# Reset gate of a recurrence from scaled 16-bit parts, with the state's parts made half by half

## The diff under test

Reset now uses the same scheme as update: `u_rz` holds both gates' matrices in two fp16 parts with one common scale. The state is stored multiplied by 64 (`h64`), and its high, full and low parts are made for each half by VectorE; ScalarE makes none of them. Candidate products go through `k` outside and `m` inside. The reset and update matrices are loaded together ahead of the first inputs, into `u_raw`.

```diff
-            def gate_product(gate, parity, sl, m, k, rhs):
-
-                return pe.matmul(gate_steps(gate, parity, m)[:, sl], u[:, k, gate * D + m * P:gate * D + (m + 1) * P],
-                                 rhs, start=False, stop=(k == KC - 1), skip_group_check=True)
-
-            def update_product(parity, sl, m, k, part, state):
-
-                return pe.matmul(gate_steps(Z_GATE, parity, m)[:, sl], uz[:, part, k, m * P:(m + 1) * P], state[:, k, :],
+            def candidate_product(parity, sl, m, k):
+
+                return pe.matmul(gate_steps(H_GATE, parity, m)[:, sl], u_cand[:, k, m * P:(m + 1) * P], rh[:, k, :],
+                                 start=False, stop=(k == KC - 1), skip_group_check=True)
+
+            def gate_product(gate, parity, sl, m, k, part, state_part):
+
+                return pe.matmul(gate_steps(gate, parity, m)[:, sl],
+                                 u_rz[:, part, k, gate * D + m * P:gate * D + (m + 1) * P], state_part[:, k, :],
                                  start=False, stop=False, skip_group_check=True)
...
-                    h = [hT[:, k, bass.ds(t * B, B)] for k in range(KC)]
                     for k in range(KC):
-                        pe.wait_ge(s_h, t * KC + (k + 1))
+                        pe.wait_ge(s_h_high, t * KC + (k + 1) - KC)
+                        for gate, m in ((R_GATE, 0), (Z_GATE, 0), (Z_GATE, 1), (R_GATE, 1)):
+                            if k == 0 and (gate, m) == (R_GATE, 1):
+                                pe.wait_ge(s_cand, t * KC)
+                            for part in range(2):
+                                gate_product(gate, parity, sl, m, k, part, h_high)
+                    for k in range(KC):
+                        pe.wait_ge(s_h_low, t * KC + (k + 1) - KC)
                         for m in range(KC):
-                            if k == 0 and m == 1:
-                                pe.wait_ge(s_cand, t * KC + KC)
-                            last = gate_product(R_GATE, parity, sl, m, k, h[k])
+                            last = gate_product(R_GATE, parity, sl, m, k, 0, h_low)
                             if k == KC - 1:
                                 last.then_inc(s_rgate, 1)
-                    pe.wait_ge(s_h_high, t + 1)
-                    for part in range(2):
-                        for m in range(KC):
-                            for k in range(KC):
-                                update_product(parity, sl, m, k, part, h_high)
-                    pe.wait_ge(s_h_low, t + 1)
                     for m in range(KC):
                         for k in range(KC):
-                            last = update_product(parity, sl, m, k, 0, h_low)
+                            last = gate_product(Z_GATE, parity, sl, m, k, 0, h_low)
                     last.then_inc(s_zgate, 1)
...
-                    for m in range(KC):
-                        for k in range(KC):
-                            if m == 0:
-                                pe.wait_ge(s_rh, t * KC + (k + 1) - KC)
-                            last = gate_product(H_GATE, parity, sl, m, k, rh[:, k, :])
-                        last.then_inc(s_cgate, 1)
+                    for k in range(KC):
+                        pe.wait_ge(s_rh, t * KC + (k + 1) - KC)
+                        for m in range(KC):
+                            if k == 0 and m == 1:
+                                pe.wait_ge(s_r, t * KC)
+                            last = candidate_product(parity, sl, m, k)
+                            if k == KC - 1:
+                                last.then_inc(s_cgate, 1)
...
-            def state_high(t):
-
-                act.wait_ge(s_h, t * KC + 2 * KC)
-                act.activation(h_high[:], hT[:, :, bass.ds(t * B + B, B)], ACT.Copy, scale=STATE_SCALE).then_inc(s_h_high, 1)
...
-            def state_low(t):
-
-                dve.wait_ge(s_h_high, t + 2)
-                dve.scalar_tensor_tensor(h_low[:], hT[:, :, bass.ds(t * B + B, B)], STATE_SCALE, h_high[:],
-                                         ALU.mult, ALU.subtract).then_inc(s_h_low, 1)
+            def state_low(t, k):
+
+                dve.wait_ge(s_h, t * KC + (k + 1))
+                dve.tensor_tensor(h_low[:, k], state(t + 1)[:, k], h_high[:, k], ALU.subtract).then_inc(s_h_low, 1)
...
-                for k in range(KC):
-                    dve.wait_ge(s_cand, t * KC + (KC + k + 1))
-                    dve.tensor_tensor(zc[:, k, :], update[:, k, :], cand[:, k, :], ALU.mult).then_inc(s_zc, 1)
+                def weighed(k):
+                    dve.wait_ge(s_cand, t * KC + (k + 1))
+                    dve.scalar_tensor_tensor(zc[:, k, :], cand[:, k, :], STATE_SCALE, update[:, k, :], ALU.mult,
+                                             ALU.mult).then_inc(s_zc, 1)
+
+                def high(k):
                     dve.wait_ge(s_zc, t * KC + (k + 1) - KC)
-                    dve.tensor_tensor(h_new[:, k, :], zc[:, k, :], kept[:, k, :], ALU.subtract).then_inc(s_h, 1)
+                    if not last:
+                        dve.tensor_tensor(h_high[:, k], zc[:, k, :], kept[:, k, :], ALU.subtract).then_inc(s_h_high, 1)
+
+                def full(k):
+                    dve.tensor_tensor(state(t + 1)[:, k], zc[:, k, :], kept[:, k, :], ALU.subtract).then_inc(s_h, 1)
+
+                weighed(0)
+                high(0)
+                weighed(1)
+                full(0)
+                high(1)
+                full(1)
+                if not last:
+                    for k in range(KC):
+                        state_low(t, k)
...
-            dve.wait_ge(s_uz_raw, 16)
-            dve.tensor_reduce(z_range[:, 0:1], u[:, :, Z_GATE * D:(Z_GATE + 1) * D], mybir.AxisListType.XY, ALU.max,
-                              apply_absolute_value=True).then_inc(s_z_range, 1)
+            dve.wait_ge(s_urz_raw, 16)
+            dve.tensor_reduce(rz_range[:, 0:1], u_raw, mybir.AxisListType.XY, ALU.max,
+                              apply_absolute_value=True).then_inc(s_rz_range, 1)
```

More of the change, by code:

```diff
@@ L43 @@
 BIAS = 127
-UZ_TOP = 14
-UZ_FLOOR = BIAS - 40
+U_TOP = 14
+U_FLOOR = BIAS - 40
 STATE_BITS = 6
@@ L87, in adaln_attn_ffn_kernel @@
         sb("early_rows", [P, (TILES - TILES // 4) * D], F32, early)
-        uz = sb("uz", [P, 2, KC, D], F16, early)
+        u_rz = sb("u_rz", [P, 2, KC, 2 * D], F16, early)
         h_high = sb("h_high", [P, KC, B], F16, early)
         h_low = sb("h_low", [P, KC, B], F16, early)
-        z_range = sb("z_range", [P, 4], F32, early)
-        z_scale = sb("z_scale", [P, 3], F32, early)
+        rz_range = sb("rz_range", [P, 4], F32, early)
+        rz_scale = sb("rz_scale", [P, 3], F32, early)
         early.close()
@@ L96, in adaln_attn_ffn_kernel @@
         recurrence = ExitStack()
-        hT = sb("hT", [P, KC, (T + 1) * B], F32, recurrence)
+        h64 = sb("h64", [P, KC, (T + 1) * B], F32, recurrence)
         recurrence.close()
@@ L162, in adaln_attn_ffn_kernel @@
         w_raw, c_raw = raw[:, 0:KC], raw[:, KC:2 * KC]
+        u_raw = rows[:, 2 * KC * GATES * D:2 * KC * (GATES + 1) * D].rearrange("p (n c) -> p n c", n=KC)
         banks = [ctx.enter_context(nc.psum_tensor(f"bank{n}", [P, 512], F32)) for n in range(8)]
@@ L202, in adaln_attn_ffn_kernel @@
         s_hidden_split = sem("s_hidden_split")
[L204 to L208, removed]
+        s_urz_raw = sem("s_urz_raw")
+        s_rz_range = sem("s_rz_range")
+        s_rz_spread = sem("s_rz_spread")
+        s_rz_scale = sem("s_rz_scale")
+        s_u_rz = sem("s_u_rz")
         s_wz_hi = sem("s_wz_hi")
         s_wz_split = sem("s_wz_split")
-        s_z_term = sem("s_z_term")
         s_h_high = sem("s_h_high")
@@ L307, in hidden, with state @@
         def hidden(g):
-            return (hT[:, :, bass.ds(g * GCOLS + B, GCOLS)], *group(g))
+            return (h64[:, :, bass.ds(g * GCOLS + B, GCOLS)], *group(g))
+        def state(t):
+            return h64[:, :, bass.ds(t * B, B)]
         def expert_piece(n):
@@ L348, in _ @@
             sp.dma_start(stage[:, 1], xT_v[:, :, GCOLS:2 * GCOLS]).then_inc(s_stage[1], 16)
-            for gate in (R_GATE, H_GATE):
-                cols = slice(gate * D, (gate + 1) * D)
-                sp.dma_start(u[:, :, cols], u_in.rearrange(kview, p=P)[:, :, cols]).then_inc(s_u, 16)
+            sp.dma_start(u_cand[:], u_v[:, :, H_GATE * D:GATES * D]).then_inc(s_u, 16)
             sp.dma_start(wqvk[:], wqvk_in.rearrange(kview, p=P)).then_inc(s_wqvk, 16)
@@ L381, in _ @@
             sp.wait_ge(s_wr_split, 1)
-            sp.wait_ge(s_vterm, 1)
+            sp.wait_ge(s_u_rz, 2)
+            sp.wait_ge(s_vterm, GATES)
             x_v = x_in.rearrange("(j p) d -> p j d", p=P)
@@ L556, in _ @@
             act.wait_ge(s_zgate, 1)
[L557 to L560, removed]
+            act.activation(update[:], update_bank(0)[:, 0], ACT.Sigmoid, scale=rz_scale[:, 1:2]).then_inc(s_z, 1)
+            seed(1)
             def input_high(i, parity):
```

(116 more changed lines are left out.)

35 lines of the change are left out of this document (10 added, 25 removed).

## The program it belongs to

```python
def step(h, xs):
    xzt, xrt, xht = xs                      # x @ W_z, x @ W_r, x @ W
    z = sigmoid(xzt + h @ U_z + vz)         # vz = video @ C_z + b_z
    r = sigmoid(xrt + h @ U_r + vr)
    hh = tanh(xht + r * h @ U + vh)
    h_new = (1.0 - z) * h + z * hh
    return (h_new, h_new)
```

## Where the time went without the edit

| | us |
|---|---|
| median of 3 runs (lowest, highest) | 510.12 (509.8, 510.78) |
| the profiled execution, its time | 510.56 |
| the profiled execution, its span | 508.7 |
| TensorE matmul busy | 495.9 |
| VectorE busy | 342.7 |
| ScalarE busy | 205.5 |

### Its profile

The page is one execution under the profiler, slowest core; times in us unless marked ns, Lnnn a source line. Parts: engine busy times, 40 slices in busy tenths (PEclk is TensorE's granted clock), DMA queues, the critical chain, the costliest instruction groups (busy, mean ns, idle before and its releaser), DMA issues.

```text
span 508.7 us, 11988 instructions
## 1 busy us (share of the span) xinstructions
PE 495.9 (97%) x3767; PEld 436.6 (86%) x3767; DVE 342.7 (67%) x1027; ACT 205.5 (40%) x619; POOL 47.7 (9%) x78
## 2 busy tenths in 40 slices
PE   9999999999999999999999999987999999999996
PEld 5999999999999999986888988765888888888885
DVE  4677666667666766665776773797666766676665
ACT  4566666666666666554444342320111111111110
POOL 3000000000000000000010020233111111111110
PEclk9999999999999999999999999997999999999999
DMA  7461000101010000102000000000000000000000
GB/s 268 137 214 43 24 28 13 41 21 41 21 41 21 21 21 0 32 3 84 0 1 0 0 0 1 0 23 32 22 32 21 21 21 21 31 21 21 21 21 30
DMA packets 18501, 17.93 MB, mean 35 GB/s; under 512 B 2344, under 2 KB 17968, under 8 KB 18480
## 3 DMA queue, kind: packets, MB, share of 16 engines
q1 hardware_dynamic: 18480, 17.66, 10.7%
HBM read 13.33 MB, written 4.19 MB: 34 GB/s over the span
## 4 chain that ended last, share of the span: by engine, by line
PE 94%; DVE 2%; POOL 2%; ACT 1%; issue 1%; DVEq 0%; POOLq 0%; ACTq 0%
PE bank L1421 33%; PE bank L1178 22%; PE bank L1174 14%; PE bank L1296 5%; PE bank L1183 5%; PE bank L1369 3%; PE bank L1132 2%; PE bank L1359 1%; PE bank L1339 1%; POOL xl L465 1%; PE bank L1315 1%; PE bank L1238 1%; PE bank L1434 1%; PE bank L1350 1%; PE bank L1351 1%; PE bank L1331 1%
## 5 line engine op out<-in xcount | busy, mean ns | idle before, releaser
L1421 PE MATMUL bank<-we_hi,xh 128*128 128x512 f32 x256 | 103.4, 404 | 4.5 <-POOL xl L465 4.2
L1421 PE MATMUL bank<-we_lo,xh 128*128 128x512 f32 x256 | 102.2, 399 | 0.0
L1421 PE MATMUL bank<-we_hi,xl 128*128 128x512 f32 x256 | 102.0, 398 | 0.0
L1079 DVE SCALAR_TENSOR_TENSOR acc_b<-bank,coef,acc_b 128x256 f32<-128x256 f32 x120 | 56.8, 477 | 37.5 <-ACT acc_b L660 37.5
L1178 PE MATMUL bank<-rh,u 128*128 128x64 f32 x504 | 67.4, 277 | 0.2 <-DVE rh L864 0.2
L1178 PEld LDWEIGHTS bank<-rh,u 128*128 128x128 f32 x504 | 61.1, 190 | 2.9 <-DVE rh L864 0.4
L1178 PE MATMUL bank<-hT,u 128*128 (+1 forms) x504 | 63.1, 268 | 0.0
L1421 PEld LDWEIGHTS bank<-we_hi,xh 128*128 128x128 f32 x256 | 48.7, 190 | 16.7 <-POOL xl L465 4.6
L660 ACT COPY acc_b<-bank 128x256 f32<-128x256 f32 x32 | 11.7, 373 | 125.9 <-PE bank L1434 125.9
L1178 PEld LDWEIGHTS bank<-hT,u 128*128 128x128 f32 x504 | 62.0, 192 | 0.4
L1421 PEld LDWEIGHTS bank<-we_hi,xl 128*128 128x128 f32 x256 | 48.7, 190 | 11.8
(11 more groups left out here) (177 smaller groups left out, 771.5 us busy)
## 6 DMA issues: line engine op xcount, KB each, us to landing
stage<-in_xT SPq DMA_DIRECT2D x16, 256.0 KB, 2.5
rows<-in_x SPq DMA_DIRECT2D x4, 1024.0 KB, 6.8
out<-acc_a SPq DMA_DIRECT2D x32, 128.0 KB, 1.7
we_stage<-in_weT SPq DMA_DIRECT2D x8, 256.0 KB, 2.8
rows<-in_c SPq DMA_DIRECT2D x1, 768.0 KB, 4.3
u<-in_u SPq DMA_DIRECT2D x3, 256.0 KB, 6.3
rows<-in_w SPq DMA_DIRECT2D x2, 384.0 KB, 5.7
wqvk<-in_wqvk SPq DMA_DIRECT2D x1, 192.0 KB, 6.6
```

The lines of the kernel that those rows point to most:

```text
L1079: dve.scalar_tensor_tensor(odd_sum, pair[:, D:2 * D], coef[:, bass.ds(j * E + 2 * q + 1, 1)], odd_sum, ALU.mult, ALU.add).then_inc(s_pair_ ...
L1421: last = pe.matmul(banks[pair_banks[p][q]][:], x[:, p, k, :], w[:, k, cols], start=(n == 0), stop=(n == KC * SPLITS - 1))
```

## Expected

It took a step's floor as 3.42 us, unchanged, with a late low part adding 0.13: 6.5 us over 48 looped steps, nearly nothing over unrolled ones, some 1.5 us at the start. Forecast 518 us, range 511 to 525.

## Timing with the edit

New time over old: 1.0045, so close to no change.

The changed kernel takes 512.61 us (median of 5 runs, 511.73 to 513.38) where the kernel before takes 510.19 (509.8 to 510.78): 1.0045 of it, with an interval of 1.0031 to 1.006. It is slower by 2.4 us; 518 was forecast.

The account below looks back on a forecast made before the run.

Parts of the forecast that it names:

- the gain of TensorE's work: Recurrence: TensorE's work falls by some 0.4 us a step, 25 us over 63 steps, but the step's floor stays 3.42.
- the floor of a step: Recurrence step after the change: 1.01 + 0.66 + 0.83 + 0.92, again 3.42 us.
- 0.83 for the way through sigmoid and `rh`: Recurrence step: from first-half reset products through sigmoid and `rh` to the candidate, about 0.83 us in all.
- 0.92 for the candidate: Recurrence step: the last part of the 3.42 us floor, 0.92 us.
- the loop step of 3.55 us: Looped steps: each takes about 3.55 us, 0.13 more, 6.5 us over the 48 looped steps.
- 1.8 us behind the candidate's last pass: VectorE's halves: the second low part comes 1.8 us after the candidate, where 1.67 was wanted.
- the 0.14 us that a sum had waited: VectorE's halves: a sum waits 0.14 us more behind its product where the address moves with the loop; low waits so on full.
- nearly nothing over the unrolled ones: Unrolled recurrence steps: the change adds nearly nothing.
- Start: 1.5 us were forecast: Before the recurrence: both gates' matrices ahead of the first weights, longer range reduction and longer splits, some 1.5 us.
- 0.69 was forecast: Start: the range is reduced over twice the elements, 0.69 us more.

## Afterwards

### Why the prediction was wrong in size and right in direction

**Main cause.** The change took TensorE work out of a step that a way through ScalarE and VectorE then closes in the same 3.40 us. TensorE was busy 17.9 us less, and the 48 loop steps took 164.03 us where they took 163.99. Moving 0.36 us of TensorE's work a step out from ahead of the reset sums (update products behind, a second input piece ahead of the candidate) left the loop at 163.94. Shortening each reset sigmoid by 0.089 us made the kernel 4.5 us faster (4.35 over the recurrence in the traces). With that TensorE work moved, letting the reset products not wait for the low part of the state made it 6.4 us faster again (7.1 in the traces). The 2.4 us that were lost come from around the loop: a later first step (1.91 us in the one pair of profiles, where the start scatters by as much) and unrolled steps that had taken 3.30 or 3.16 us and take 3.40 now (+1.26 in sum over all unrolled steps).

**Right: the gain of TensorE's work would not be had.** The prediction had the floor of a step at 3.42 us, since all high products stand ahead of the reset sums and too little is left to cover the sigmoid and `rh`. A step measures 1.00 of input pieces, 0.67 of 16-bit products, 0.31 of sigmoid, 0.24 of `rh`, 0.06 between them and 1.10 to the end of the candidate's products, 3.38 in all, where the trace has 3.40 from one step's 16-bit products to the next's. The forecast split it otherwise, with 0.83 for the way through sigmoid and `rh` and 0.92 for the candidate, where this chain has 0.61 and 1.10. And the reason given for the floor is not what holds the step there. With the update gate's high products put behind the reset sums, and one of the input pieces behind the candidate put ahead of it, the step stayed at 3.40, because the way through the low part closes at 3.40 by itself. TensorE's order alone would close some 0.05 us sooner (estimate, from the 0.45 us that the low products take in the loop and 0.40 where nothing is waited for). That the two ways come out so near each other is chance.

**Wrong: the loop step of 3.55 us, because the low part was expected 1.8 us behind the candidate's last pass.** It is there 1.55 us behind (from 98.88, where the first input piece starts, to 100.43, where the second low part ends). The forecast charged the 0.14 us that a sum had waited behind the end of its product, for a loop address, to the new halves as well, and to the low part behind the full one. That wait did not come back. An operation that needs the result of the one just ahead starts 0.26 to 0.27 us behind the other's start (99.14 to 99.40, 99.54 to 99.81), where in the old loop it was 0.37 (103.63 to 104.00) and in the old unrolled steps already 0.26. All others start 0.13 to 0.14 us apart though each lasts 0.22. This one term was 6.5 us of the forecast (0.13 x 48 is 6.2), and the loop measured +0.04. The Trainium skill, page "VectorE: DVE Perf Modes", section "The DRAIN you can't avoid", has the next operation start only when the pipeline is empty, and adds that a next one that is not held back starts earlier. The trace agrees with the addition for these halves.

**Two terms that I did not have, and that cancel.** The reset sigmoid now takes its scale from a tile, 0.310 us instead of 0.224. And `rh` starts 0.03 us behind the sigmoid in 36 of the 48 loop steps, where it had been 0.14 or more behind in the whole old loop (the sigmoid of 102.03 ends at 102.25 there, and `rh` follows at 102.39):

```profile
102.39 0.45 DVE L864 TENSOR_TENSOR rh<-reset,hT 128x64 f32<-128x64 f32 x2
```

In the unrolled steps there was no such 0.14 to win, so there the slower sigmoid is a plain loss. The Trainium skill, page "ScalarE: Activation LUTs", section "What ACT_TABLE_LOAD costs", gives about 93 ns for each per-partition pointer operand of an activation; the trace shows 86, and 89 with the scale made a constant.

**Wrong: "nearly nothing over the unrolled ones".** They cost 1.26 us. The last four have no input pieces, so TensorE was no limit there: the old order took 3.16, the new closed way 3.40.

**Start: 1.5 us were forecast, 1.91 were seen in the profile.** Both gates' matrices come first (the range begins at 8.02 instead of 6.49) and reducing twice the elements takes 1.22 instead of 0.69, so 0.53 more where 0.69 was forecast. With the range taken from one matrix and the other loaded later, the first reset sigmoid came 0.7 us sooner than in the same kernel without that change (16.67 against 17.39), but the time, 512.59 against 512.8, does not resolve it. Six traced kernels with the order of loads of the change have their first reset sigmoid between 17.14 and 19.02 us. How the 1.9 us split between load, reduction and the scatter of the first landings stays open.

**The direction was right, but not for the reason given.** Most of the forecast loss was to come from the loop, which lost nothing. The time rose by the start, which was forecast, and by the unrolled steps, which were put at nothing; that the sum still went up is in part luck.

Start and steps make 3.2 us, the runs say 2.4 with an interval of about 1.6 to 3.1. Behind the recurrence the low-clock stretch differs by about 1 us between executions of kernels that compute the same. That does not explain the gap: at the same mean clock of 0.996 or 0.997 the medians are 512.55 and 510.16, again 2.4 apart. The scatter of the start is the likely rest, and it stays open.

### What to carry to other kernels

Before counting what a lighter engine gives back, close the loop of a recurrence once without it: candidate, halves, low part, gate, product. If that way is as long as the step already is, less work only makes the engine wait, and the test is cheap: move one piece of its work into the gap and see whether the wait grows by as much (0.11 us less of pieces gave 0.12 us more of wait here). Look too at stretches where the heavy engine has little to do, as the last steps here; they show the length of the closed way directly. And count small operands on that way: a scale from a tile instead of a constant cost 0.09 us each time, 4.5 us of the kernel.

### What the runs showed that was not expected

- Two VectorE operations on halves of 64 columns start 0.13 to 0.14 us apart though each is recorded with 0.22; where the second waits for the first one's result it is 0.26 to 0.27.
- A sigmoid of 128x64 with its scale in a tile takes 310 ns, with a constant 221 to 224.
- `rh` started 0.14 us behind its sigmoid in the old loop, whose addresses come from registers, and 0.03 in the old unrolled steps. In the new loop it is 0.03 in 36 of 48 steps and 0.08 to 0.14 in the other twelve, which are the steps of 3.44 to 3.51. That the loop address is what delays it, and why that hides now, was not tried.
- TensorE went to the lower clock level around the end of a gap of some 4 us and stayed there for 6 to 7 us in one execution and 3 to 4 in another. The time from the first attention product to the end was 277.8 to 278.3 us in the four traces with a mean clock of 0.990 or 0.993, and 276.9 to 277.0 in the four with 0.996 or 0.997.
